# Graph attention on eight cores: head chunks of 6, 4, 3, 3 in place of 5, 4, 4, 3, b of chunk 0 from projected columns, and a new order of the first steps

**Profile.** One profiled execution on the slowest core, in us unless ns is written; L12 is line 12 of the kernel. 1 busy time (PEld: TensorE's weight loads), 2 busy tenths in 40 slices (PEclk: granted clock), 3 DMA queues, 4 the chain that ended last, 5 costly groups with the idle time before them and its releaser, 6 DMA issues. The chain is left out here.

```text
span 719.6 us, 18747 instructions; the slowest of 8 cores (714.4 to 719.6 us)
## 1 busy us (share of the span) xinstructions
PE 675.3 (94%) x7716; PEld 588.8 (82%) x7716; DVE 544.3 (76%) x1091; ACT 520.3 (72%) x908; POOL 47.8 (7%) x30
## 2 busy tenths in 40 slices
PE   6789979989999999999999999999979999998996
PEld 5567757767989999998999999988979989687742
DVE  6699989886977978854899767358797684788725
ACT  4456767776998798764997768439979885699713
POOL 0133333430000000000000000000000000000000
PEclk9999999999999999999999999999999999999999
DMA  8899799953424424432433343414545554000002
GB/s 251 257 299 304 228 311 332 258 235 118 163 89 133 133 64 131 132 104 74 135 115 120 117 135 118 162 56 138 205 161 170 169 153 159 16 2 2 2 1 117
DMA packets 29642, 105.57 MB, mean 147 GB/s; under 512 B 3301, under 2 KB 3301, under 8 KB 29302
## 3 DMA queue, kind: packets, MB, share of 16 engines
q1 hardware_dynamic: 29558, 104.38, 45.3%
HBM read 85.46 MB, written 18.91 MB: 145 GB/s over the span
## 5 line engine op out<-in xcount | busy, mean ns | idle before, releaser
L750 ACT ACTIVATE m<-arow,bs 128x512 int8<-128x512 f32 x512 | 321.6, 709 | 17.5 <-PE acc L618 9.7
L618 PE MATMUL acc<-vals,m 128*128 128x130 f16 x4096 | 250.1, 220 | 3.7 <-DVE vals L1039 3.6
L618 PEld LDWEIGHTS acc<-vals,m 128*128 128x128 fp8e4 x4096 | 243.9, 97 | 6.4 <-DVE vals L1039 4.4
L543 PE MATMUL yb<-wy,hT 128*128 128x260 f16 (+1 forms) x512 | 134.4, 263 | 10.6 <-DVE bs L940 10.5
L545 PE MATMUL yb<-wy,hT 128*128 128x260 f16 (+1 forms) x512 | 133.9, 262 | 0.0
L544 PE MATMUL yb<-wy,hT 128*128 128x260 f16 (+1 forms) x512 | 133.8, 261 | 0.0
L543 PE MATMUL yb<-wx,hT 128*128 128x260 f16 (+1 forms) x416 | 118.8, 286 | 8.2 <-DVE hT L905 6.1
L545 PE MATMUL yb<-wx,hT 128*128 128x260 f16 (+1 forms) x416 | 118.7, 285 | 0.0
L544 PE MATMUL yb<-wx,hT 128*128 128x260 f16 (+1 forms) x416 | 118.7, 285 | 0.0
L769 ACT ACTIVATE vals<-prod 128x520 f16<-128x520 f32 x128 | 75.4, 640 | 48.6 <-PE acc L618 24.3
L1039 DVE SCALAR_TENSOR_TENSOR vals<-vals,prod 128x520 f16<-128x520 f16 x128 | 83.5, 694 | 19.1 <-ACT vals L769 19.1
(11 more groups left out here) (145 smaller groups left out, 766.1 us busy)
## 6 DMA issues: line engine op xcount, KB each, us to landing
hT<-hT_by_tile SPq DMA_DIRECT2D x87, 512.0 KB, 3.4
seq_y<-x SPq DMA_DIRECT2D x32, 512.0 KB, 10.5
hT_by_tile<-hT SPq DMA_DIRECT2D x20, 512.0 KB, 9.0
hidT<-adj SPq DMA_DIRECT2D x16, 512.0 KB, 11.5
arow<-a_by_head SPq DMA_DIRECT2D x16, 256.0 KB, 4.4
wst<-w_out SPq DMA_DIRECT2D x8, 512.0 KB, 4.8
hT_by_tile<-prod SPq DMA_DIRECT2D x6, 512.0 KB, 8.8
hT_by_tile<-hid SPq DMA_DIRECT2D x6, 512.0 KB, 9.6
```

The lines of the kernel that those rows point to most:

```text
L543: pe.matmul(y, left[:, 0, k, :], hi[:, k, c0:c1], start=k == 0, stop=False)
L618: i = pe.matmul(acc[:, it, m * 2 * DC:(m + 1) * 2 * DC], mask[:, j, it * P:(it + 1) * P], vals[:, u % V_SLOTS, j, m].rearrange("p x d -> p ...
L750: i = act.activation(m1[:, u % M1_SLOTS, j, :].bitcast(I8), arow[:, h % AROW_SLOTS, :], ACT.Sign, bias=bs[:, h, b * BLK + j:b * BLK + j + 1])
```

**Starting point.**

| what | us |
|---|---|
| median of 3 runs | 723.72 (723.31 to 724.18) |
| profiled execution, slowest core (core 7), first to last instruction | 719.6 |
| what lies around it, against the median | 4.1 |
| span of the 8 cores | 714.4 to 719.6 |
| PE busy | 675.3 (94%) |
| DVE busy | 544.3 (76%) |
| ACT busy | 520.3 (72%) |
| POOL busy | 47.8 (7%) |

**Computes.**

```python
h = jnp.maximum(_layernorm(x, axis=-1), 0.0)
seq = (h @ W_seq).reshape(N, H, DH)
score1 = jnp.einsum('nhd,d->hn', seq, a1)
score2 = jnp.einsum('nhd,d->hn', seq, a2)
scores = jax.nn.leaky_relu(score1[:, :, None] + score2[:, None, :], negative_slope=ALPHA)
scores = scores + (1.0 - adj)[None, :, :] * MASK_VAL
attn = jax.nn.softmax(scores, axis=-1)
hidden = jnp.einsum('hij,jhd->ihd', attn, seq).reshape(N, D_IN)
out = x + jax.nn.elu(hidden @ W_out + b_out)
```

**Change tried.** The chunks become 6, 4, 3 and 3 heads. In chunk 0 each step multiplies 6 x 64 = 384 columns in place of 320, and from step 10 on (`B_FROM`) 6 x 65 = 390: the six added columns give b, and ACT copies them out. Their weights `wa` come from eight POOL multiplies on the staged weights (L548) and eight sums on DVE in steps 3 to 6. For tiles 0 to 9 b is still taken from the projected rows, now in steps 10 to 14, one pair of tiles in each. Chunk 2 falls from 260 to 195 columns.

At the start x of tile 1 is loaded ahead of the second half of the weights, its statistics are taken before tile 0's low part, and the transposes of tiles 1 and 2 stand inside steps 0 and 1. The first two pieces of adj are loaded before the first item. adj is staged in buffers of the masks, and the turned hidden rows lie in several free places. The second weights are loaded at item 4 in place of 1.

```diff
-CH = (5, 4, 4, 3)
+CH = (6, 4, 3, 3)
 NP = len(CH)
...
-COLS = (BCOL[0],) + tuple(n * DC for n in CH[1:])
+COLS = tuple(n * DC for n in CH)
...
-ADJ_AT = tuple(1 + 25 * n // 15 for n in range(ADJ_CHUNKS))
+ADJ_AT = (None, None, 0, 1) + tuple(3 + 2 * n for n in range(ADJ_CHUNKS - 4))
...
+WA0_AT = {3 + k // 2: (k - k % 2, k - k % 2 + 1) for k in range(K)}
+WA_AT[3 + K // 2] = 0
+B_FROM = 3 + K // 2 + 3
...
+TURN_INSIDE = {0: 3, 1: 6}
+TURNED_SLOT, OWN_SLOT = 3, 4
+FIRST_PAIRS = CH[0] // 2
...
-B0 = [(t, t + 1) for t in range(0, T - 2, 2)] + [(T - 2,), (T - 1,)]
+B0 = [(t, t + 1) for t in range(0, B_FROM, 2)]
+B0_AT = {B_FROM + i: i for i in range(len(B0))}
...
+        adj_stage = [m0[:, s].rearrange("p j i -> p (j i)").bitcast(F32) for s in range(M0_SLOTS)]
+        adj_stage.append(hidT_first[:].rearrange("p k x i -> p (k x i)").bitcast(F32)[:, 0:ADJ_CHUNK * OWN])
...
+        hidT = [hidT_first[:, k] for k in range(FIRST_PAIRS)]
+        hidT += [turned_home[:, k * OWN:(k + 1) * OWN].bitcast(F16).rearrange("p (x i) -> p x i", x=2) for k in range(K - 1 - FIRST_PAIRS)]
+        hidT.append(wx_f[:, 2 * D:2 * D + OWN].bitcast(F16).rearrange("p (x i) -> p x i", x=2))
...
                 load_x(0)
                 load_w(0)
+                load_x(1)
                 load_w(1)
                 for n, a in enumerate((a1, a2)):
                     sp.dma_start(a_rows[:, n * DH:(n + 1) * DH], a.rearrange("(o d) -> o d", o=1)).then_inc(a_loaded, 16)
-                for t in range(1, 7):
+                for t in range(2, 7):
                     load_x(t)
+                load_adj(0)
+                load_adj(1)
                 for n, (q, u) in enumerate(ITEMS):
                     if q is not None and q < T:
...
-                    if n in (1, T + 6, 2 * T - 4):
-                        load_w_later(1 + (1, T + 6, 2 * T - 4).index(n))
+                    if n in (4, T + 6, 2 * T - 4):
+                        load_w_later(1 + (4, T + 6, 2 * T - 4).index(n))
...
+                pool.wait_ge(a12_made, 1)
+                for k in range(K):
+                    pool.wait_ge(wlo_made, k + 1)
+                    rows = w_stage[:, k, :].rearrange("p (h d) -> p h d", d=DH)
+                    pool.tensor_tensor(rows, rows, a12[:, 1:2, :].to_broadcast([P, CH[0], DH]), ALU.mult).then_inc(w0a_made, 1)
                 for n in range(ADJ_CHUNKS):
                     make_adj(n)
                 top_of_all(0)
...
+                    n_cols = COLS[c] if q >= B_FROM else BCOL[0]
+                    if q == B_FROM:
+                        pe.wait_ge(wa_lo_made, 1)
...
+                        if q - 2 >= B_FROM:
+                            pe.wait_ge(b0_copied, q - 1 - B_FROM)
                     for k in range(K):
                         if q == 0:
                             pe.wait_ge(wlo_made, k + 1)
-                        i = multiply(yb[:, q % 2, 0:COLS[c]], hTs[slot(v)], k, weights(c), 0, COLS[c])
+                        if TURN_INSIDE.get(q) == k:
+                            turn(q + 1, 0)
+                            turn(q + 1, 1)
+                        i = multiply(yb[:, q % 2, 0:n_cols], hTs[slot(v)], k, weights(c), 0, n_cols)
...
-                        if 0 < q and q + 1 < T:
+                        if q not in TURN_INSIDE and q + 1 < T:
                             turn(q + 1, 0)
                             turn(q + 1, 1)
                         project(q)
                         if q == 0:
-                            turn(1, 0)
-                            turn(1, 1)
...
+                    if t >= B_FROM:
+                        act.activation(bs[:, 0:CH[0], t], yb[:, t % 2, BCOL[0]:COLS[0]], ACT.Copy, scale=Y_UNSCALE).then_inc(b0_copied, 1)
...
                 root(0)
+                split_hi(0, 0)
                 norm(0)
-                split_hi(0, 0)
                 split_hi(0, 1)
                 split_hi(0, 2)
-                for n in range(2):
-                    take_hi(0, n)
+                take_hi(0, 0)
+                root(1)
+                take_hi(0, 1)
+                norm(1)
                 for k in range(3, K):
                     split_hi(0, k)
-                    if k == 5:
-                        root(1)
-                norm(1)
...
-                        if q == 0:
-                            root(2)
-                        if q + 2 < T:
+                        if q not in TURN_INSIDE and q + 2 < T:
                             norm(q + 2)
                         if q + 1 < T:
                             for p in range(2):
                                 take_hi(q + 1, p)
+                        if q in TURN_INSIDE:
+                            if q == 0:
+                                root(2)
+                            norm(q + 2)
                         for i in ROOTS.get(q, ()):
...
-                    dve.wait_ge(wa_prod_made, n + 1)
+                    n = K * c + k
+                    of = wst[:, k * BCOL[c]:(k + 1) * BCOL[c]] if c else w_stage[:, k, :]
+                    rows = of.rearrange("p (h d) -> p h d", d=DH)
+                    if c:
+                        dve.wait_ge(wlo_made, n + 1)
+                        dve.tensor_tensor(rows, rows, a12[:, 1:2, :].to_broadcast([P, CH[c], DH]), ALU.mult
+                                          ).then_inc(wa_prod_made, 1)
+                        dve.wait_ge(wa_prod_made, n - K + 1)
+                    else:
+                        dve.wait_ge(w0a_made, k + 1)
+                    if k == 0 and c:
+
...
+                    else:
+
+                        dve.wait_ge(adj_made, ADJ_CHUNKS - ADJ_SLOTS + u + 1)
...
                 spread(0)
-                for k in range(3):
-                    split_lo(0, k)
+                split_lo(0, 0)
+                spread(1, at_once=False)
+                split_lo(0, 1)
+                scales(1)
                 for n in range(2):
                     take_lo(0, n)
-                for k in range(3, 5):
-                    split_lo(0, k)
-                spread(1)
-                for k in range(5, K):
+                for k in range(2, K):
                     split_lo(0, k)
                 before = ended = None
                 for n, (q, u) in enumerate(ITEMS):
...
-                    if n == T:
-                        take_b0(len(B0) - 1)
...
-                        if q == 0:
-                            spread(2)
                         if q + 1 < T:
                             for p in range(2):
                                 take_lo(q + 1, p)
+                        if q == 0:
+                            spread(2)
+                            dve.wait_ge(a_spread, 1)
+                            dve.tensor_copy(a12[:].rearrange("p n d -> p (n d)"), acc[:, 0, 0:2 * DH]).then_inc(a12_made, 1)
+                            dve.wait_ge(a12_made, 1)
                         if q in SCALED_LATER:
                             scales(SCALED_LATER[q])
                         for t in SPREAD.get(q, ()):
                             spread(t)
-                        if q == 1:
-                            dve.wait_ge(a_spread, 1)
-                            dve.tensor_copy(a12[:].rearrange("p n d -> p (n d)"), acc[:, 0, 0:2 * DH]).then_inc(a12_made, 1)
-                            dve.wait_ge(a12_made, 1)
-                        if q and q % 2 == 0:
-                            take_b0(q // 2 - 1)
-                        if q == T - 1:
-                            take_b0(len(B0) - 2)
+                        for k in WA0_AT.get(q, ()):
+                            sum_wa(0, k)
+                        if q in B0_AT:
+                            take_b0(B0_AT[q])
                     if q is not None:
                         if q >= T and n % T:
                             take_y(q)

```

More of the change, by code:

```diff
@@ L301, in build_program @@
         wo_in = wst[:].rearrange("p (s d) -> p s d", s=2)
-        seq_x3, seq_y3 = (s[:, 3].rearrange("p t d -> p (t d)") for s in seqs)
+        seq_y3 = seq_y[:, 3].rearrange("p t d -> p (t d)")
+        turned_home, own_home = (seq_x[:, s].rearrange("p t d -> p (t d)") for s in (TURNED_SLOT, OWN_SLOT))
         wx_f = wx[:].rearrange("p x k d -> p (x k d)").bitcast(F32)
@@ L415, in load_adj @@
                         sp.wait_ge(adj_made, n - ADJ_SLOTS + 1)
-                    sp.dma_start(adj_stage[:, n % ADJ_SLOTS], adj[n]).then_inc(adj_loaded[n % ADJ_SLOTS], 16)
+                    sp.dma_start(adj_stage[n % ADJ_SLOTS], adj[n]).then_inc(adj_loaded[n % ADJ_SLOTS], 16)
                 def load_arow(h):
@@ L745, in compare @@
                     c, t = CHUNK[h], BLK * b + j
-                    if c == 0:
+                    if c == 0 and t < B_FROM:
                         act.wait_ge(b0_taken, B0_OF[t] + 1)
+                    elif c == 0:
+                        act.wait_ge(b0_copied, t - B_FROM + 1)
                     else:
@@ L871, in _, with spread @@
             def _(dve):
```

(8 more changed lines are left out.)

39 lines of the change are left out of this document (16 added, 23 removed).

**Estimate beforehand.** PE's columns were taken as the bound in chunks 1 and 2, PE and DVE both near 90% in chunk 0. Stretches 66.6 + 111.2 + 182.8 + 129.0 + 112.8 + 104.4 = 706.8, plus 4.1 around: 711 us against 723.7; range 700 to 722.

**After the run.** The edit saved 1.7% of the run time.

| | median us | of runs | ratio to the kernel before, 95% interval |
|---|---|---|---|
| before, same chip | 723.95 | | 1 |
| the change | 711.55 | 710.71 to 711.9 | 0.9827 [0.9811, 0.9843] |

The account below looks back on a forecast made before the run.

Parts of the forecast that it names:

- PE's own work: All chunks: chunk 0 gains 22 us of columns, chunk 2 loses 21, units move 15.1 from chunk 3 to chunk 1.
- the change lives from waits: Whole kernel: PE has 1 us more to do, so any gain must come from its waits, 12 us of them in the start.
- DVE loses one pair of operations for every two tiles: Rest of chunk 0: DVE's step falls from about 4.0 us to 3.1, against 4.8 of PE.
- Start to tile 9: Up to the end of step 9: 66.6 us, -0.6; step 0 begins at 15.0, step 1 at 20.2.
- DVE's bunch in steps 10 to 14: Chunk 0: b of a pair in every step makes five steps 29.3 us against 24.1; PE loses 3.0.
- Losses in chunks 1 to 3: PE time lost, judged by ACT's busy share: 6.0 us in chunk 1, 3.5 in chunk 2, 1.5 in chunk 3.
- POOL's products: Rival for the start: POOL's eight products hold DVE for 1.04 us each, +8, total 719; chance 0.08.
- SP's wait for POOL: Start: x of tile 11, queued behind it, is issued by 42 us and needed at 52; hidden up to 2.2 us a product.
- What lies around the span: Outside the measured stretches: 4.1 us, added to the span of 706.8.
- All waits go: Rival, 702 us: DVE's bunch costs 1, chunk 1 loses 1.5, chunk 2 0.7, 9 less in all; chance 0.12.
- Both dense chunks lose what chunk 3 lost: Rival for chunks 1 and 2: each loses 10.5 us, +11.5, total 722 to 723, no change; chance 0.10.
- own pace: Rival for chunks 1 and 2: a unit's own chain, not PE, sets 8.56 us each, +31, total 741; chance 0.07.

Follow-up runs that it names:

- f2: The kernel before with the 6, 4, 3, 3 chunks, buffer places and later adj and second-weight loads only; old start, b on DVE: 710.4 us, ratio 0.984.
- e3: The change with b of chunk 0 wholly on DVE: 384 columns in all steps, no POOL products or ACT copies; 709.4 us, ratio 0.980.
- f4: The change with DVE's five pairs of b in steps 10 to 12, in place of 10 to 14: 714.4 us, ratio 0.9883.
- h1: g2 with DVE emptying `yb` ahead of masks, low parts and products in steps 1 to 5 of chunk 3 alone: 701.6 us, ratio 0.9709.
- g2: e3 with the own x loads at item 28 of chunk 3, not 8, and 16 unread PE transposes behind tile 0's: 705.7 us, ratio 0.9776.
- a0: The changed kernel as it is, run again as anchor on another chip: 711.7 us, ratio 0.9836.

**Why the prediction was right, and where it wasn't.**

**PE's own work: right.** Columns and units moved as counted. 23 distances of 384 columns, from 50.29 to 54.04 us, are 0.163 us each as forecast. The chunks got longer or shorter by what the sum said, and f2 shows the cut into chunks bringing the gain by itself.

**That the change lives from waits: right, with the wrong owner.** The sum took the waits of chunk 0's rest from 9.9 to 5.5 us (they came to 1.4) and named DVE's relief by b from columns among the reasons. e3 and f2 show that the six-head step does it alone: it lasts 4.75 us where DVE needs 4.1 (90.4 in 22 steps). The step that failed is "DVE loses one pair of operations for every two tiles", entered as a relief where nothing waited for DVE any more. Without it the total would have been 2 us lower.

**Start to tile 9: mis-sized, 66.6 for 68.5.** The order of events held (14.3 for 15.0; tile 3's norm does hold PE, until 27.14). The waits behind step 0 came to 3.4 us for the 3.5 taken. Missing was 1.7 us of half clock in step 0, on half of the cores. I had seen PE's idle time ahead of step 0 and had given it no price beyond its length.

**DVE's bunch in steps 10 to 14: mis-sized, 3.0 for 1.0 to 1.4.** The excess was about right; the lateness that PE tolerates was 2.1 for 3.5 to 4 (estimated from f4). On core 1, 0.8 of the 1.4 us is a product for `wa` that was stretched beside POOL (below). Why the tolerance is nearly twice what I counted from one low part's due time, no run isolates.

**Losses in chunks 1 to 3: mis-sized, and the gauge is at fault.** I read ACT's busy share as the risk. Chunk 1 came to ACT 153.2 of 176.8 us of PE work, 87%, as worked out (154.5), and lost 2.2 us (6.0 forecast). Chunk 3 at 75% (85.5 of 113.4) lost 6.9 and 1.7 of clock (1.5 forecast). The waits stand where a step is short, 2.0 us, and DVE's emptying of `yb` is queued behind work that waits for ACT's eight compares. h1 shows this by turning that queue round: PE's waits on `bs` in chunk 3 fall from 4.6 us on every core of g2 to 1.0 to 1.3, with ACT busy for 85.0 us, as against 85.5 in the change. Before had four such waits in its chunk of 195 columns too; I took them to go with four units, and 4.6 of the 8.7 us stayed. The claim that chunk 3 would show "under 3 us of PE waits" was wrong for the change.

**POOL's products: rival rightly refused.** A product took 1.003 us. The forecast was 1.04. The prediction's estimate from the Trainium skill ("GPSIMD Engine Reference", Elementwise — side-by-side cycle accounting) was 0.85. Up to tile 9 the medians add up to 67.6 and 68.5 with them (the change and a0) and to 68.1 without (e3). Single DVE operations beside them were stretched, from 0.16 to 0.82 (below), with nothing lost that shows.

**SP's wait for POOL: hidden, as said.** From 27.9 us on, x was not late in chunk 0 on any core.

**What lies around the span: wrong, 4.1 for 1.8.** I set one execution's span beside the median of other executions. In the profiled execution 710.71 less 708.9 is 1.8, and all profiled runs here show 1.8. The span was forecast 2.1 us too short and this term 2.3 too long, so the forecast of 711 stands closer to 711.55 than its parts deserve. Inside the span luck helped too: three stretches were forecast 10.2 us too short together and three 8.0 too long, and chunk 3 alone was 7.5 off.

**The other rivals.** "All waits go" (702) was half right: chunk 1 and the bunch behaved nearly as it said, chunks 2 and 3 did not. h1, at 701.6, comes to the same time by other means, with b on DVE and PE kept at work ahead of step 0. "Both dense chunks lose what chunk 3 lost" and "own pace" fell with chunk 1's 179.0 us, 7.5 us a unit.

**What to carry to other kernels.**

Widening the first chunk paid since it put PE's work beside a DVE that was late; once it had, relieving DVE by more PE work became a loss, so ask again after each part of a change which engine has the slack. Don't gauge a dense stretch by an engine's busy share: look at its shortest step, and at what stands ahead of the instruction that frees PE's buffer. An order that helps in one chunk can hurt in the next, where other work shares the queue, so try it by chunk. And compare a span with the time of the same execution only.
